# Zero products for TensorE in the first image, a fill moved to GpSimd, and new orders on all four engines, in a two-layer vision block on eight cores

## What was changed

TensorE gets 46 products of a zero tile ahead of its first real work, and in image 0 further ones ahead of `tok` (10), `x1T` (24), `qk1` (6), `s1` (10) and `ctx` (8); they write PSUM that the next real product overwrites. The zeroing of `pT[96:128]` moves from VectorE's `prep` 6 to a new `prep` 3 of GpSimd. All four entries of `ORDER` are new, for the opening, the steady part and the closing; the set of phases per image stays. In the opening VectorE now does `prep` 0 ahead of `tok`, and three further `prep` phases instead of two before `x1T`.

```diff
--- before.py
+++ after.py
-VALUES_READY, OUTPUT_READY = 1, 2
+VALUES_READY, OUTPUT_READY, PADDED2 = 1, 2, 3
 SUM_SCALE = 4096.0
+IDLE_FIRST = 46
+IDLE_BEFORE = {"tok": 10, "x1T": 24, "qk1": 6, "s1": 10, "ctx": 8}
...
 ORDER = {
     "pe": """
-tok@0 x1T@7 qk1@0 s1@67 s1@45 qk1@3 v1@2 tok@1 s1@67 qk1@0 s1@34 s1@12 s1@56 x1T@0 ctx@7 qk1@0 ctx@4 ctx@3 s1@56 s1@12 qk1@0
...
+tok@0 x1T@1 qk1@0 qk1@7 v1@6 s1@45 s1@23 tok@6 qk1@7 s1@01 s1@45 s1@23 s1@67 x1T@0 ctx@1 qk1@0 ctx@5 ctx@4 qk1@3 v1@2 s1@01
...
     "dve": """
-fold tok prep prep prep x1T prep prep prep qk1 prep fold s1 s1 qk1 tok s1 qk1 s1 ctx s1 s1 x1T ctx ctx qk1 cl cl fold cl s1
-s1 qk1 wo tok s1 qk1 x2T s1 ctx s1 s1 x1T ctx var ctx rstd rstd rstd qk1 cl cl fold cl s1 rstd s1 qk1 wo tok s1 rstd rstd
-qk1 s2 x2T s2 s2 s2 s1 s2 s2 nm nmT gl gate ctx gate gate s1 s1 x1T ctx gs var ctx rstd rstd on rstd qk1 on cl cl fold cl on
-s1 rstd s1 qk1 wo tok s1 rstd rstd qk1 s2 x2T proj s2 s2 s2 s1 s2 s2 nm nmT gl gate ctx gate gate s1 s1 x1T ctx gs var ctx
...
+fold prep tok prep prep prep x1T prep qk1 prep prep fold s1 s1 qk1 tok s1 qk1 s1 ctx s1 x1T s1 ctx ctx cl qk1 cl cl fold s1
+s1 qk1 wo tok s1 qk1 x2T s1 ctx s1 x1T s1 ctx var ctx cl rstd rstd rstd qk1 cl cl fold rstd s1 s1 qk1 wo rstd tok s1 qk1
+rstd s2 x2T s2 s2 s2 s2 s2 s1 nm ctx nmT gl gate gate gate s1 x1T s1 ctx gs var ctx cl rstd rstd rstd qk1 cl cl on on fold
+rstd on s1 s1 qk1 wo rstd tok s1 qk1 rstd proj s2 x2T s2 s2 s2 s2 s2 s1 nm ctx nmT gl gate gate gate s1 x1T s1 ctx gs var
...
     "act": """
-prep nx1 x1T prep qk1 prep prep prep qk1 prep s1 s1 v1 qk1 s1 nx1 s1 x1T s1 s1 ctx qk1 ctx ctx qk1 s1 s1 v1 nx2 qk1 s1 x2T
-qk qk nx1 s1 qk qk qk qk x1T s1 var var s1 ctx qk1 ctx bh ctx v2 bh qk1 bh s1 s1 v1 v2 v2 v2 nx2 qk1 bh s1 x2T bh bh qk qk
-nx1 s1 qk qk qk gate qk e2 e2 e2 e2 e2 e2 x1T s1 var var s1 oS ctx oS qk1 ctx bh oh oh ctx oS v2 oh bh qk1 bh s1 s1 v1 v2 v2
-v2 nx2 qk1 bh s1 x2T bh bh qk qk nx1 s1 qk qk qk gate qk e2 e2 e2 e2 e2 e2 x1T s1 var var s1 oS ctx oS qk1 ctx bh oh oh ctx
...
+prep nx1 prep x1T qk1 prep qk1 prep v1 prep prep s1 s1 qk1 s1 nx1 s1 x1T s1 s1 ctx qk1 ctx ctx qk1 v1 s1 s1 nx2 qk1 s1 x2T
+qk nx1 qk qk qk s1 qk qk x1T s1 var var s1 ctx qk1 ctx bh ctx qk1 v1 v2 bh bh s1 s1 v2 nx2 qk1 v2 bh s1 x2T bh v2 bh qk nx1
+qk qk qk s1 gate qk e2 e2 e2 e2 e2 e2 qk x1T s1 var var s1 ctx oS oS qk1 ctx bh ctx qk1 oh v1 oS oh v2 oh bh bh s1 s1 v2 nx2
+qk1 v2 bh s1 x2T bh v2 bh qk nx1 qk qk qk s1 gate qk e2 e2 e2 e2 e2 e2 qk x1T s1 var var s1 ctx oS oS qk1 ctx bh ctx qk1 oh
...
     "pool": """
-root1 nx1l h1b prep root1 prep nx1l prep h1b root2 nx2l root1 sq sq nx1l sq sq sq sq h2b bias bias bl bias bias h1b root2 bl
-nx2l bl bl bias bias bl root1 bl sq sq nx1l mgx sq sq sq sq h2b bias bias bl bias ol ol ol bias h1b root2 bl nx2l bl bl bias
-bias bl root1 bl sq sq nx1l mgx sq sq sq sq h2b bias bias bl bias ol ol ol bias h1b root2 bl nx2l bl bl bias bias bl root1
...
+root1 nx1l prep h1b prep prep root1 prep nx1l h1b root2 root1 nx2l sq h2b sq sq nx1l sq sq sq bias bias bl bias bl h1b root2
+bl bias root1 nx2l bl bias bias bl bl sq h2b sq mgx sq nx1l sq sq sq bias bias bl bias ol ol ol bl h1b root2 bl bias root1
+nx2l bl bias bias bl bl sq h2b sq mgx sq nx1l sq sq sq bias bias bl bias ol ol ol bl h1b root2 bl bias root1 nx2l bl bias
...
-    "pool": {... "prep": range(0, 3), ...},
+    "pool": {... "prep": range(0, 4), ...},
...
+        idle_x = sb("idle_x", [128, TP], F16)
+        ordered = sb("ordered", [128, 1])
...
+        s_idle = ctx.enter_context(nc.semaphore("idle_operand_ready"))
...
+                if n == 3:
+                    pool.wait_ge(s_const, QK_READY)
+                    link(nc.gpsimd.memset(ordered[:], 0.0))
+                    nc.gpsimd.memset(pT[96:128], 0.0).then_inc(s_values, 1)
+                    pool.wait_ge(s_values, PADDED2)
...
+            def idle_products(o, count):
+
+                for _ in range(count):
+                    mm(o[:, 0:TP], idle_x[:, 0:128], idle_x[:])
+
+            pe.wait_ge(s_idle, 1)
+            idle_products(banks[:, 7, :], IDLE_FIRST)
...
                 wait_room(pe, img, "tok", 0)
+                if img == 0:
+                    idle_products(o, IDLE_BEFORE["tok"])
...
                 wait_room(pe, img, "x1T", 0)
+                if img == 0:
+                    idle_products(psum(img, "x1T", 0), IDLE_BEFORE["x1T"])
...
                 wait_room(pe, img, "qk1", g)
+                if img == 0 and g == 0:
+                    idle_products(o, IDLE_BEFORE["qk1"])
...
                 wait_room(pe, img, "s1", n)
+                if img == 0 and n == 0:
+                    idle_products(o[:, 0, :], IDLE_BEFORE["s1"])
...
                 wait_room(pe, img, "ctx", g)
+                if img == 0 and g == 0:
+                    idle_products(o, IDLE_BEFORE["ctx"])
...
                 if img == 0:
                     act.wait_ge(s_const, ROWS_READY)
+                    act.wait_ge(s_values, PADDED2)
...
+            V.memset(idle_x[:], 0.0).then_inc(s_idle, 1)
             V.memset(xs[:], 0.0)
...
                     V.tensor_scalar(ln_b[:, 0:1], ln_b[:, 0:1], E2 ** -0.5, None, ALU.mult).then_inc(s_const, 1)
-                    V.memset(pT[96:128], 0.0)
                     dve.wait_ge(s_load_v, 16 * len(value_loads))
```

More of the change, by code:

```diff
@@ L154 @@
     "pe": """
-tok@0 x1T@7 qk1@0 s1@67 s1@45 qk1@3 v1@2 tok@1 s1@67 qk1@0 s1@34 s1@12 s1@56 x1T@0 ctx@7 qk1@0 ctx@4 ctx@3 s1@56 s1@12 qk1@0
-wo@7 v1@4 tok@3 s1@56 qk1@7 x2T@0 qk@7 qk@6 s1@45 qk@7 qk@6 qk@3 qk@7 s1@01 s1@56 x1T@2 ms@7 ms ms ctx@4 rstd@7 rstd@3 qk1@2
-rstd@0 ctx@1 ctx@5 rstd@3 v2@0 s1@67 s1@12 qk1@4 wo@0 v1@5 v2@3 v2@6 tok@7 v2@0 rstd@1 s1@23 s2@45 qk1@0 rstd@6 x2T@7 s2@01
-s2@45 s2@23 qk@6 qk@7 s1@01 s2@45 s2@23 qk@6 qk@7 qk@4 nmT@5 qk@6 st@01 st@23 st@45 st@67 st@01 st@23 s1@45 s1@67 x1T@0 gT@1
@@ L159 @@
[L159 to L197, removed]
@@ L198 @@
-st@23 st@01 st@67 st@45 st@23 gT@0 sm@1 sm sm o2@7 o2@6 gb@7 gb@5 o2@4 gb@3 proj@0
+tok@0 x1T@1 qk1@0 qk1@7 v1@6 s1@45 s1@23 tok@6 qk1@7 s1@01 s1@45 s1@23 s1@67 x1T@0 ctx@1 qk1@0 ctx@5 ctx@4 qk1@3 v1@2 s1@01
+s1@67 wo@5 tok@4 qk1@5 s1@67 x2T@0 qk@7 qk@6 s1@45 qk@7 qk@6 qk@7 qk@6 s1@23 s1@01 x1T@4 ms@5 ms ms ctx@4 qk1@7 rstd@6
+rstd@5 rstd@3 ctx@2 ctx@4 qk1@6 rstd@5 v1@0 s1@12 s1@34 v2@7 wo@0 tok@5 v2@7 qk1@6 rstd@0 rstd@7 v2@1 v2@2 s1@34 s2@01 s2@56
+x2T@7 s2@34 s2@01 qk@7 qk@5 s2@23 s2@67 s1@01 qk@4 qk@5 qk@2 nmT@3 qk@7 st@56 st@34 st@01 st@56 st@23 st@01 sm@4 s1@56 s1@23
@@ new lines @@
+gT@0 x1T@1 sm sm ms@7 ms ms ctx@1 o2@5 o2@6 qk1@0 rstd@7 rstd@2 rstd@3 ctx@4 ctx@1 qk1@2 rstd@3 gb@0 gb@5 v1@4 s1@67 s1@01
+o2@5 gb@4 v2@3 wo@5 tok@4 v2@3 qk1@2 rstd@5 rstd@6 v2@7 v2@3 s1@01 proj@5 s2@67 s2@01 x2T@2 s2@45 s2@67 qk@2 qk@3 s2@01
+s2@45 s1@67 qk@2 qk@3 qk@0 nmT@1 qk@5 st@34 st@12 st@67 st@34 st@01 st@67 sm@2 s1@34 s1@01 gT@6 x1T@7 sm sm ms@5 ms ms ctx@7
+o2@3 o2@4 qk1@2 rstd@6 rstd@5 rstd@0 ctx@1 ctx@3 qk1@4 rstd@0 gb@2 gb@7 v1@1 s1@56 s1@23 o2@7 gb@1 v2@0 wo@7 tok@1 v2@0
+qk1@4 rstd@7 rstd@5 v2@6 v2@0 s1@23 proj@7 s2@45 s2@12 x2T@3 s2@67 s2@45 qk@3 qk@0 s2@12 s2@67 s1@34 qk@5 qk@2 qk@1 nmT@0
@@ new lines @@
+qk@2 st@67 st@34 st@01 st@56 st@34 st@01 sm@7 s1@56 s1@34 gT@0 x1T@1 sm sm ms@2 ms ms ctx@1 o2@5 o2@0 qk1@6 rstd@7 rstd@0
+rstd@2 ctx@3 ctx@1 qk1@7 rstd@0 gb@2 gb@4 v1@3 s1@56 s1@12 o2@4 gb@3 v2@0 wo@4 tok@3 v2@0 qk1@7 rstd@4 rstd@5 v2@6 v2@2
+s1@01 proj@4 s2@67 s2@01 x2T@3 s2@45 s2@67 qk@3 qk@2 s2@01 s2@34 s1@56 qk@7 qk@0 qk@7 nmT@4 qk@3 st@12 st@45 st@67 st@01
+st@45 st@67 sm@2 s1@01 s1@45 gT@6 x1T@7 sm sm ms@3 ms ms ctx@7 o2@0 o2@6 qk1@1 rstd@0 rstd@2 rstd@3 ctx@4 ctx@0 qk1@2 rstd@3
+gb@1 gb@5 v1@4 s1@67 s1@01 o2@5 gb@4 v2@3 wo@5 tok@4 v2@3 qk1@2 rstd@5 rstd@6 v2@7 v2@3 s1@01 proj@5 s2@67 s2@01 x2T@2 s2@45
@@ new lines @@
+s2@67 qk@2 qk@3 s2@01 s2@45 s1@67 qk@2 qk@3 qk@0 nmT@1 qk@5 st@34 st@12 st@67 st@34 st@01 st@67 sm@2 s1@34 s1@01 gT@6 x1T@7
+sm sm ms@5 ms ms ctx@7 o2@3 o2@4 qk1@2 rstd@6 rstd@5 rstd@0 ctx@1 ctx@3 qk1@4 rstd@0 gb@2 gb@7 v1@1 s1@56 s1@23 o2@7 gb@1
+v2@0 wo@7 tok@1 v2@0 qk1@4 rstd@7 rstd@5 v2@6 v2@0 s1@23 proj@7 s2@45 s2@12 x2T@3 s2@67 s2@45 qk@3 qk@0 s2@12 s2@67 s1@34
+qk@5 qk@2 qk@1 nmT@0 qk@2 st@67 st@34 st@01 st@56 st@34 st@01 sm@7 s1@56 s1@34 gT@0 x1T@1 sm sm ms@2 ms ms ctx@1 o2@5 o2@0
+qk1@6 rstd@7 rstd@0 rstd@2 ctx@3 ctx@1 qk1@7 rstd@0 gb@2 gb@4 v1@3 s1@56 s1@12 o2@4 gb@3 v2@0 wo@4 tok@3 v2@0 qk1@7 rstd@4
@@ new lines @@
+rstd@5 v2@6 v2@2 s1@01 proj@4 s2@67 s2@01 x2T@3 s2@45 s2@67 qk@3 qk@2 s2@01 s2@34 s1@56 qk@7 qk@0 qk@7 nmT@4 qk@3 st@12
+st@45 st@67 st@01 st@45 st@67 sm@2 s1@01 s1@45 gT@6 x1T@7 sm sm ms@3 ms ms ctx@7 o2@0 o2@6 qk1@1 rstd@0 rstd@2 rstd@3 ctx@4
+ctx@0 qk1@2 rstd@3 gb@1 gb@5 v1@4 s1@67 s1@01 o2@5 gb@4 v2@3 wo@5 tok@4 v2@3 qk1@2 rstd@5 rstd@6 v2@7 v2@3 s1@01 proj@5
+s2@67 s2@01 x2T@2 s2@45 s2@67 qk@2 qk@3 s2@01 s2@45 s1@67 qk@2 qk@3 qk@0 nmT@1 qk@5 st@34 st@12 st@67 st@34 st@01 st@67 sm@2
```

(46 more changed lines are left out.)

66 lines of the change are left out of this document (33 added, 33 removed).

## What the kernel has to compute

```python
h = tokens(x)                                  # rfft2 of patches -> einsum with proj_w; + cls, + pos_emb; 197 x 192
h = h + attn(layernorm(h), Wq, bq, Wk, bk, Wv, bv, Wo, bo)        # 12 heads of 16
h = h + ffn(layernorm(h), ...)                                    # 12 heads of 64

def attn(x):  # q, k, v = x@W + b; softmax(q k^T / 4) v; @ Wo + bo
def ffn(x):
    q, k, v = x @ qkv_w + qkv_b                # 12 heads x 64
    q, k = layernorm(q, q_norm), layernorm(k, k_norm)
    o = softmax(q * 64**-0.5 @ k^T) @ v
    # per-head gates: 2 shared heads, 10 routed heads with the top 2 kept
    return (gates * o) @ proj_w + proj_b
```

## Where the time went without the edit

| | us |
|---|---|
| median of 3 runs | 756.64 (756.53 to 779.15) |
| the profiled execution | 755.51 |
| its span, slowest core (1) | 753.7 |
| spans of the 8 cores | 752.1 to 753.7 |
| PE / DVE / ACT / POOL busy | 694.4 / 570.3 / 550.4 / 417.4 |
| mean granted TensorE clock, die 0 / die 1 | 0.976 / 0.961 |

### One profiled run, no edit

One profiled execution on the slowest core, in us unless ns is written; L12 is line 12 of the kernel. 1 busy time (PEld: TensorE's weight loads), 2 busy tenths in 40 slices (PEclk: granted clock), 3 DMA queues, 4 the chain that ended last, 5 costly groups with the idle time before them and its releaser, 6 DMA issues.

```text
span 753.7 us, 25054 instructions; the slowest of 8 cores (752.1 to 753.7 us)
## 1 busy us (share of the span) xinstructions
PE 694.4 (92%) x9720; PEld 587.6 (78%) x9720; DVE 570.3 (76%) x1644; ACT 550.4 (73%) x1621; POOL 417.4 (55%) x544
## 2 busy tenths in 40 slices
PE   4338788999999999999999999999999999999986
...
DVE  3685577888778787978877787879788777887562
ACT  1277777778787778878787877788787878875542
POOL 4413356574747656555737476565657374748451
PEclk9995899999999999999999999999999999999999
...
## 3 DMA queue, kind: packets, MB, share of 16 engines
...
## 4 chain that ended last, share of the span: by engine, by line
PE 76%; ACT 9%; DVE 6%; POOL 5%; issue 3%; DMA 1%; SPq 0%; POOLq 0%; ACTq 0%; DVEq 0%
PE banks L686 73%; ACT p L1032 3%; ACT parts L988 2%; ACT xn L988 2%; PE banks L723 2%; POOL qkb L663 2%; POOL qkn L658 1%; POOL parts L619 1%; POOL rstd L603 1%; ACT qkc L1044 1%; DMA ident<-in_ident 1%; POOL oT L677 1%; DVE pT L1188 1%; PE banks L861 0%; DVE nmax L1239 0%
## 5 line engine op out<-in xcount | busy, mean ns | idle before, releaser
L1032 ACT ACTIVATE p<-banks,nmax 99x197 f32<-99x197 f32 x384 | 157.0, 434 | 2.3 <-DVE nmax L1239 2.2
L658 POOL TENSOR_TENSOR qkn<-qkn,ln_b 128x396 f32<-128x396 f32 x96 | 88.8, 939 | 94.7 <-DVE qkn L1332 94.7
L686 PE MATMUL banks<-qkb 64*99 64x197 f16 x2304 | 128.9, 249 | 2.8 <-POOL qkb L663 2.2
L1239 DVE TENSOR_REDUCE nmax<-banks 99x4 f32<-99x788 f32 x96 | 92.1, 976 | 41.3 <-PE banks L686 41.3
L686 PEld LDWEIGHTS banks<-qkb 64*99 64x99 f16 x2304 | 106.6, 123 | 12.3 <-issue 5.3
L663 POOL TENSOR_TENSOR qkb<-qkn,qkb 128x396 f16<-128x396 f32 x96 | 89.8, 945 | 10.2 <-ACT qkb L1052 10.0
L686 PE MATMUL banks<-x2T,wqkc 128*128 128x198 f16 (+1 forms) x960 | 92.8, 251 | 1.9 <-DVE x2T L1275 1.1
L1338 DVE TENSOR_REDUCE nmax<-banks 99x4 f32<-99x788 f32 x96 | 89.3, 971 | 0.8 <-PE banks L686 0.6
L686 PEld LDWEIGHTS banks<-x2T,wqkc 128*128 128x128 f16 (+1 forms) x960 | 82.0, 98 | 6.9 <-issue 1.3
L1032 ACT ACTIVATION_READ_ACCUMULATOR p<-banks,nmax 99x1 f32 x384 | 83.1, 217 | 0.0
L652 POOL TENSOR_TENSOR sq<-qkc 128x396 f32<-128x396 f32 x96 | 78.6, 847 | 5.2 <-ACT qkc L1044 5.2
(11 more groups left out here) (159 smaller groups left out, 1439.1 us busy)
## 6 DMA issues: line engine op xcount, KB each, us to landing
...
```

The source lines that it names most:

```text
L658: nc.gpsimd.tensor_tensor(normed, normed, ln_b[:].unsqueeze(2).to_broadcast([128, 2, TP]), op=ALU.add).then_inc(s_qkb.up(), 1)
L686: return nc.tensor.matmul(o, l, r, start=first, stop=last)
L1032: last = nc.scalar.activation(p1[0:TC, h, c, :], o[0:TC, j, c * T:c * T + T], ACT.Exp, bias=nmax1[:, c, h:h + 1], accum_out=sum1[:, c, h:h ...
L1239: V.tensor_reduce(nmax1[:, :, 2 * n:2 * n + 2].rearrange("p c h -> p h c"), pair(img, "s1", n)[0:TC, :, 0:2 * T].rearrange("p h (c q) -> p ...
```

## On the chip

Run time went down by 1.2%.

| | before | after |
|---|---|---|
| median, us | 756.73 | 747.66 |
| the profiled execution, us | 755.51 | 747.53 |
| its span, slowest core, us | 753.7 | 745.7 |
| ratio of the times | | 0.988, 95% interval 0.9865 to 0.9895 |

The kernel is 1.2% faster, 9.1 us.

What follows compares the result with a forecast made beforehand. TensorE was taken to bound the steady part, with the change acting in the first 130 us. Gains of 3 + 2.5 + 4.5 + 1.5 = 11.5 us were to bring 756.6 to about 745 us, range 736 to 755.

Steps and rivals of the forecast that it cites:

- TensorE bounds the steady part and new orders bring nothing there: Between 300 and 700 us: TensorE busy 398.41 of 400 us, so no change beyond a microsecond or two either way.
- A faster clock through the idle products, 3 + 2.5 + 1.5 us: First 130 us: TensorE's early products at full rate; 3 of 6.6, 2.5 of 3.9, and perhaps 1.5 us from later stretches.
- The preparation step ahead of the token addition takes most of that gain back: Opening, VectorE: this step waits for loaded weights and takes back most of the first two clock gains, leaving 3 of 6.6 us.
- The fill and the reduction off VectorE's chain, 4.5 of 6.5 us: VectorE, 38.7 to 55 us: pT zeroing (4.00 us) to idle GpSimd, reduction (2.47 us) ahead of x1T; 4.5 us counted.
- ScalarE's share: Opening: ScalarE's part of the same preparation follows VectorE's closely, so only 4.5 of 6.5 us were counted.
- That durations told the clock better than the profile's clock row: Early slices: 16 products taking 5.42 against 2.76 us mean 1.2 against 2.4 GHz, though the profile prints 1.00.

## Review

### Why the total held and two of its steps did not

The prediction was 745 us, with a range of 736 to 755; 747.66 were measured. The main cause of the gain is VectorE's queue in the opening. VectorE's fold of image 1, on which that image's token product waits, moved from 54.1 to 42.8 us because three pieces of work left the stretch in front of it. Undone one at a time in the changed kernel, they cost, by the differences of the ratios to the kernel before (0.0042, 0.0038, 0.0039 of 756.5 us):

| moved | us |
|---|---|
| zeroing of pT, from VectorE to GpSimd | 3.2 |
| first weight preparation, from behind the token addition to the wait before it | 2.9 |
| second mean reduction, from behind the x1T copy to the wait before it | 2.9 |
| sum; the measured gain is | 9.0; 9.1 |

Each ratio is known to about 0.0017, so a single term may be 1 to 2 us off, and that the sum meets the gain to 0.1 us is chance. What ties the sum down is the kernel with all three undone, and the idle products out too, while the other new orders stay: its cores 4 to 7 end at 751.8 to 754.1 us, where the kernel before has 752.6 to 753.5 on them, and the fold is back at 54.8 us. Measured from the first copy of the token weights to VectorE's copy of nmT in image 0, a step of layer two, the three cost 2.5, 2.7 and 2.6 us one at a time, 7.8 in sum, and 8.1 undone together with the idle products out.

Point by point:

- TensorE bounds the steady part and new orders bring nothing there: right. The distance between images stayed 41.5 us, though VectorE's busy time in 400 us fell from 323.73 to 316.75 us, and GpSimd's bias addition from 939 to 853 ns each (mean over the run).
- A faster clock through the idle products, 3 + 2.5 + 1.5 us: this step failed. With all idle products taken out of the changed kernel the time was 747.52 us, the same. Added alone to the kernel before they gave a ratio of 0.9973, about 2 us. They do shorten the first products (on core 1 the token product of image 0 took 3.45 us instead of 4.93), but VectorE now has its preparation in front of the addition that waits for that product, so that the addition came 1.4 us earlier than in the kernel before, where 3 were counted; at 63 us the clock is low in either kernel (ten products in 1.83 us, 1.04 in the steady part); and the eight products ahead of the first `ctx` phase took 1.52 us where TensorE had other work, of which about 0.4 us was lost. And the time is that of the slowest core: the 24 products behind the 46 idle ones took 5.96 us on one core and 7.89 on another, against 7.97 without.
- The preparation step ahead of the token addition takes most of that gain back: it does stand in front, the product ending at 23.3 us and the preparation at 24.3, but the move has another side that the forecast had no term for. With the step put back behind the addition the kernel took 2.9 us longer: VectorE loses a wait that it could fill, and GpSimd's power operation takes 3.48 us beside it instead of 0.72. Both were in the trace before, VectorE's wait of 5.59 us for the product and the power with 3.48 us for 99x2 values. How the 2.9 us divide between them is open.
- The fill and the reduction off VectorE's chain, 4.5 of 6.5 us: the right mechanism, a little too small; 3.2 and 2.9 us, about 6.1. ScalarE's share, which was to hold them back, followed closely but did not: it finished its part of the second weight at 40.1 us, and VectorE took it up at 40.2 without a pause. GpSimd was not idle for the fill, though: there the 4.0 us stand on the chain, between the power and the subtraction that image 1 needs. Put back on VectorE it delays the fold by 5.0 us, but the kernel by 3.2.
- Not foreseen: the closing is 2 us longer (the last three distances between images 104.1 us for 102.2). The kernel with the three moves and the idle products undone has it too, 104.0, and makes it good with about 2 us in the opening, so the new orders outside the three moves bring nothing in sum. Which exchange in the closing does it was not tried.

So 7 us of the forecast came from a clock that, in the changed kernel, gave the slowest core nothing, and 4.5 us of the gain came on top of the forecast, 2.9 for the preparation and 1.6 for the fill and the reduction. That the total was only 2.7 us off is in good part luck: two errors of opposite sign.

That durations told the clock better than the profile's clock row stood the test: in the first 50 us of the kernel before the row says 1.00 (the third number from the end in the line below, after the busy times of the engines), and 16 token products took 5.42 us against 2.76 in the steady part. The Trainium skill, TensorE: Matmul & The Clock Gate, Part 1, says that an idle TensorE falls to 1.2 GHz and that the records of the clock gate have been seen to be unreliable; the two durations agree with both.

```profile
0.00:50.00 50.00, 19.58 (x91) 16.36 (x92) 28.25 (x52) 16.36 (x24) 17.95 (x17) 1.00 0.63 196
```
